# Weight quantisation with one block per partition and SBUF-to-SBUF placing, in place of transposed tiles

**Profile.** The page is one execution under the profiler, slowest core; times in us unless marked ns, Lnnn a source line. Parts: engine busy times, 40 slices in busy tenths (PEclk is TensorE's granted clock), DMA queues, the critical chain, the costliest instruction groups (busy, mean ns, idle before and its releaser), DMA issues.

```text
span 297.3 us, 3366 instructions; the slowest of 8 cores (279.0 to 297.3 us)
## 1 busy us (share of the span) xinstructions
PE 253.9 (85%) x1127; PEld 188.8 (64%) x1127; DVE 187.7 (63%) x348; ACT 117.8 (40%) x207; POOL 134.1 (45%) x113
## 2 busy tenths in 40 slices
PE   4768999999677979999869957989798999789874
PEld 1555778889645449999744423447466887567651
DVE  1043533443757675667784899756956799997641
ACT  2112633344333125333332223344656678437610
POOL 2760342224435103322458419323944698565810
PEclk9995555555795988888868876688868888889999
DMA  6999799311209000011011100469952365360000
GB/s 167 301 322 324 201 267 321 115 37 35 71 30 281 1 0 0 2 36 37 4 27 44 46 0 0 142 212 284 299 198 73 125 241 195 117 255 0 2 0 36
DMA packets 8720, 36.05 MB, mean 121 GB/s; under 512 B 1344, under 2 KB 3360, under 8 KB 6144
## 3 DMA queue, kind: packets, MB, share of 16 engines
q1 hardware_dynamic: 6304, 26.68, 28.2%
q0 software_dynamic: 2400, 9.16, 9.8%
HBM read 34.87 MB, written 0.97 MB: 121 GB/s over the span
## 4 chain that ended last, share of the span: by engine, by line
PE 52%; DVE 16%; issue 11%; POOL 10%; ACT 4%; DMA 3%; another core or an unknown queue 2%; SPq 0%; POOLq 0%; DVEq 0%; ACTq 0%
PE ps L432 15%; PE ps L457 6%; PE ps L502 5%; PE ps L442 5%; PE ps L427 5%; PE ps L476 5%; PE ps L516 4%; POOL wo_lo L356 4%; PE ps L691 3%; POOL AT L347 3%; DMA wkv<-in_wkv 3%; POOL weights L339 2%; PE ps L463 2%; POOL wq_lo L356 1%
## 5 line engine op out<-in xcount | busy, mean ns | idle before, releaser
L329 POOL TENSOR_TENSOR Q<-U,u_sc 128x512 f32<-128x512 f32 (+1 forms) x29 | 30.7, 1058 | 85.0 <-ACT U L748 85.0
L935 DVE TENSOR_REDUCE u_bm<-ps 128x32 f32<-128x512 f32 (+2 forms) x34 | 22.4, 657 | 25.2 <-PE ps L457 24.5
L748 ACT ACTIVATE U<-U 128x512 f32<-128x512 int32 (+1 forms) x29 | 18.3, 630 | 45.6 <-DVE U L952 45.6
L476 PE MATMUL ps<-ident,Q 128*128 128x128 f32 (+1 forms) x132 | 25.6, 328 | 3.7 <-DVE Q L960 2.2
L432 PE MATMUL ps<-AT,up_area 128*128 128x128 f32 (+1 forms) x176 | 25.4, 308 | 0.0
L476 PEld LDWEIGHTS ps<-ident,Q 128*128 128x128 f32 (+1 forms) x132 | 20.3, 171 | 7.7 <-DVE Q L960 3.0
L432 PEld LDWEIGHTS ps<-AT,up_area 128*128 128x128 f32 (+1 forms) x176 | 24.4, 220 | 0.0
L347 POOL TENSOR_TENSOR AT<-wkv,maskT 128x512 f32<-128x512 f32 x8 | 13.8, 1719 | 19.6 <-ACT wkv L886 19.6
L952 DVE TENSOR_TENSOR U<-ps,u_rs 128x512 int32<-128x512 f32 (+2 forms) x34 | 22.4, 659 | 0.0
L463 PE MATMUL ps<-idle 128*128 128x512 bf16 x36 | 16.8, 525 | 6.1 <-ACT down_area L760 4.1
L983 DVE TENSOR_REDUCE mx<-ps 128x4 f32<-128x512 f32 x8 | 5.5, 692 | 25.6 <-PE ps L502 25.6
(11 more groups left out here) (171 smaller groups left out, 564.8 us busy)
## 6 DMA issues: line engine op xcount, KB each, us to landing
attn_area<-in_wq SPq DMA_DIRECT2D x6, 1024.0 KB, 6.6
attn_area<-in_wo SPq DMA_DIRECT2D x6, 1024.0 KB, 6.8
down_area<-in_wq SPq DMA_DIRECT2D x3, 1024.0 KB, 7.0
down_area<-in_wo SPq DMA_DIRECT2D x3, 1024.0 KB, 6.1
kv_area<-in_wk SPq DMA_DIRECT2D x1, 2048.0 KB, 14.6
kv_area<-in_wv SPq DMA_DIRECT2D x1, 2048.0 KB, 22.3
wkv<-in_wkv SPq DMA_DIRECT2D x1, 512.0 KB, 7.7
h_transposed<-weights SPq DMA_DIRECT2D x2, 256.0 KB, 2.3
```

Of the source, the lines that this page charges most:

```text
L329: pool.tensor_tensor(blocks(Q[0:rows, n % NQ, 0:w]), blocks(U[0:rows, n % NV, 0:w]), bcast(usc[0:rows, n % NV, 0:w // BLK], BLK), ALU.mult ...
L476: last = pe.transpose(unit_out_bank[0:w, i * P:i * P + rows], Q[0:rows, n % NQ, at:at + w], ident[0:rows, 0:rows])
L935: dve.tensor_reduce(of_unit(n, ubm), blocks(bank), AX.X, ALU.max, apply_absolute_value=True).then_inc(S["unit_max"], 1)
```

**Starting point.**

| what | us |
|---|---|
| three runs: median, lowest, highest | 296.51, 295.94, 301.95 |
| the profiled execution, span of its slowest core (7) | 297.3 |
| spans of the other cores | 279.0 to 296.9 |
| busy: PE, DVE, ACT, POOL | 253.9, 187.7, 117.8, 134.1 |
| first score product of the first attention starts | 23.3 |
| its output values are ready, in VectorE | 77.1 |
| quantised x is turned by TensorE | 108.8 |
| last store of hidden values is issued | 148.0 |
| first set of hidden values is quantised in VectorE | 177.4 to 186.2 |
| down product of ffn_0 ends | 196.6 |

**Reference program.**

```python
x = x + cross_attention_0(layernorm(x), ctx)             # 32 heads of 16, 8 key heads
x = x + ffn_0(layernorm(x))                              # below
x = x + cross_attention_1(layernorm(x), ctx, mask)       # 32 heads of 128, rotary, tanh cap
return x + block_dequantised_linear(layernorm(x)) + bias

def _int4_block_qdq(w):                                  # blocks of BLK = 16 along the inner axis
    wb = w.reshape(out, C // BLK, BLK)
    s = jnp.maximum(jnp.max(jnp.abs(wb), axis=-1, keepdims=True) / 7.0, 1e-08)
    q = jnp.round(jnp.clip(wb / s, -8.0, 7.0)) * s
def ffn_0(x):                                            # H = 512, I = 1376, SELECT = 128
    A, g = _quant_act(x, ri_in, SELECT)                  # fp8 blocks of 16, columns reordered by ri_in
    h = silu(A @ _quant_w(w_gate, ri_in).T * g) * (A @ _quant_w(w_up, ri_in).T * g)
    Am, gm = _quant_act(h, ri_mid, SELECT)               # the largest |h| is wanted before any block
    return Am @ _quant_w(w_down, ri_mid).T * gm
```

**Patch.** The quantised weights of ffn_0 no longer pass through TensorE and PSUM. w_gate and w_up are stacked on the host so that 16 gathers put each block's 16 elements on one partition, along the free axis (`WG`, 128 partitions x 16 x 2 x 344). VectorE takes the block maxima in four parts of four gathers each and joins them, then inverses and quotients over 1,376 elements at a time, as steps between the quads; ScalarE and GpSimd, or VectorE, multiply back. 64 DMAs from SBUF to SBUF (32 partitions each) then place the result as the products want it (`place`). w_down is gathered by rows as before; 44 DMAs lay it out in blocks (`lay`), VectorE and GpSimd quantise it in three sets, and 48 DMAs place it (`place_down`). The activations' columns are ordered to match (`across`). The key and value products of the second attention move into slots 5 to 8 of the quads, since their weights now lie in the area that the placed weights take; these weights are loaded at the start, with no wait for the gathers. The functions of a unit on all engines (`unit_in`, `unit_out` and the rest, shown above) are gone.

```diff
+def over(ap, n):
+    return ap.unsqueeze(1).broadcast_to([ap.shape[0], n, ap.shape[1]])
+
+
+def across(ap):
+    return ap.rearrange("p (e b) -> p b e", e=BLK)
...
+OG = 4
+NG = I0 // OG
+EC = BLK // KC
+BR = [32, 32, 22]
+NR = len(BR)
+ND = D // OG
+
+
+GU = [("part", 0, 0)] + [step for c in range(1, KC) for step in (("part", 0, c), ("join", 0, c))]
+N_MAX = len(GU)
+GU += [step for m in range(2) for step in
+      [("scale", m, 0)] + [("inverse", m, h) for h in range(2)]
+      + [("whole", m, c) for c in range(KC)] + [("back", m, c) for c in range(2, KC)]]
+DN = [(kind, r, 0) for r in (2, 1, 0) for kind in ("max", "scale", "inverse", "whole") + (("back",) if r != 1 else ())]
+N_GU = len(GU)
+STEPS = GU + DN
+TILES = [(m, r) for m, c in ((0, 0), (0, 1), (1, 0), (0, 2), (1, 1), (1, 2)) for r in range(c * KC, min((c + 1) * KC, MT))]
...
+                def place(m, first):
+
+                    sp.wait_ge(S["gu_back_pool" if first == 0 else "gu_back_dve"], 2 * (m + 1))
+                    for o in range(OG):
+                        for e in range(EC):
+                            sp.dma_start(Wup[e * 32:(e + 1) * 32, m, first:first + 2, o * NG:(o + 1) * NG],
+                                         WG[o * 32:(o + 1) * 32, first * EC + e:(first + 2) * EC:EC, m]).then_inc(gu_placed[m], 16)
+
+                def lay(r):
+
+                    for i in range(r * KC, min((r + 1) * KC, MT)):
+                        f, w = IT[i]
+                        to = i % KC * (P // BLK)
+                        for o in range(OG):
+                            sp.dma_start(WD[o * 32 + to:o * 32 + to + w // BLK, r], Wrows[0:w, i, o * ND:(o + 1) * ND]).then_inc(dn_laid[r], 16)
+
+                def place_down(r):
+
+                    sp.wait_ge(*((S["dn_back_pool"], 1) if r == 1 else (S["dn_back_dve"], 1 + (r == 0))))
+                    for o in range(OG):
+                        for e in range(EC):
+                            sp.dma_start(Wdown[e * BR[r]:(e + 1) * BR[r], r, :, o * ND:(o + 1) * ND],
+                                         WD[o * 32:o * 32 + BR[r], r, e:BLK:EC]).then_inc(dn_placed[r], 16)
...
+                sp.wait_ge(S["kp_psum"], 2)
+                sp.wait_ge(S["v1_psum"], 2)
+                place(0, 2)
+                place(0, 0)
+                place(1, 2)
+                place(1, 0)
+                sp.wait_ge(S["y0_psum"], 1)
+                for i in range(0, 2):
+                    load(i)
+                sp.wait_ge(gu_placed[0], GU_PLACED)
+                sp.wait_ge(gu_placed[1], GU_PLACED)
+                sp.wait_ge(S["rows_loaded"], 16 * MT)
+                for r in (2, 1, 0):
+                    lay(r)
+                for r in range(NR):
+                    sp.wait_ge(dn_laid[r], DN_LAID[r])
+                place_down(2)
+                place_down(1)
+                store(0)
+                place_down(0)
+                store(1)
+                store(2)
...
+                def back(m, c):
+
+                    x = WG[:, c * EC:(c + 1) * EC, m]
+                    pool.wait_ge(S["gu_float"], 2 * m + c + 1)
+                    pool.tensor_tensor(x, x, over(wsc[:, m], EC), ALU.mult).then_inc(S["gu_back_pool"], 1)
...
+                for e in range(BLK):
+                    gather(WG[:, e].rearrange("p m n -> p (m n)"), t["w_gu"], index_in[:, e:e + 1], gu_loaded[e // EC])
...
-                for s in range(BY_POOL + 1):
-                    if s == POOL_AT["norm"]:
-                        deviation(1)
-                    unit(s)
-                    if s < MT:
-                        w = IT[s][1]
-                        gather(Wdown[0:w, s], t["w_down"], ri_mid[0:w, s:s + 1], S["down_loaded"])
+                for m in range(MT):
+                    w = IT[m][1]
+                    gather(Wrows[0:w, m], t["w_down"], ri_mid[0:w, m:m + 1], S["rows_loaded"])
+                back(0, 0)
+                back(0, 1)
+                deviation(1)
+                back(1, 0)
+                back(1, 1)
+                pool.wait_ge(S["dn_float"], 1)
+                pool.tensor_tensor(WD[:, 1], WD[:, 1], over(dsc[:, 1], BLK), ALU.mult).then_inc(S["dn_back_pool"], 1)
...
+                def keys(job):
+                    pe.wait_ge(S["wk1_loaded"], 16)
+                    product(psK(job), lambda k: CT[:, k], lambda k: wk1[:, k, job * D:(job + 1) * D], KC).then_inc(S["kp_psum"], 1)
+
+                def values(half):
+                    pe.wait_ge(S["wv1_loaded"], 16)
+                    if half:
+                        pe.wait_ge(S["kr_ready"], 1)
+                    product(psV1(half), lambda k: CT[:, k], lambda k: wv1[:, k, half * D:(half + 1) * D], KC).then_inc(S["v1_psum"], 1)
...
                 for n in range(QUADS + 2):
                     if n < QUADS:
                         scores(n)
-                    unit(n)
+                    keep_clock(idle_bank, IDLE_BY_QUAD)
+                    if n in KEYS_AT:
+                        keys(KEYS_AT.index(n))
+                    if n in VALUES_AT:
+                        values(VALUES_AT.index(n))
                     if 1 <= n <= QUADS:
                         turn_weights(n - 1)
...
+                pe.wait_ge(gu_placed[0], GU_PLACED)
+                for m, r in TILES:
+                    if (m, r) == (1, 0):
+                        pe.wait_ge(gu_placed[1], GU_PLACED)
+                    tile_product(m, r)
+                for c in reversed(range(len(sets))):
+                    gathered(c)
...
+                    w = EC * BR[c]
+                    pe.wait_ge(dn_placed[c], DN_PLACED[c])
                     pe.wait_ge(S["hat_ready"], len(sets) - c)
-                    for i in range(a, b):
-                        w = IT[i][1]
-                        last = pe.matmul(psY1, AT[0:w, i], Wdown[0:w, i], start=c == len(sets) - 1 and i == a, stop=c == 0 and i == b - 1)
+                    for k in range(KC):
+                        last = pe.matmul(psY1, AT[0:w, c * KC + k], Wdown[0:w, c, k], start=c == len(sets) - 1 and k == 0, stop=c == 0 and k == KC - 1)
...
+                def whole_float(m, c):
+
+                    x = WG[:, c * EC:(c + 1) * EC, m]
+                    act.wait_ge(S["gu_whole"], m * KC + c + 1)
+                    act.activation(x, x.bitcast(I32), ACT.Copy).then_inc(S["gu_float"], 1)
...
+                flat = lambda x: x[:].rearrange("p m n -> p (m n)")
+
+                def step(i):
+
+                    kind, m, c = STEPS[i]
+                    if i >= N_GU:
+                        step_down(kind, m)
+                    elif kind == "part":
+                        out = flat(wrs if c else wbm)
+                        dve.wait_ge(gu_loaded[c], 16 * EC)
+                        if c > 1:
+                            dve.wait_ge(S["gu_max"], 2 * c - 1)
+                        dve.tensor_reduce(out, WG[:, c * EC:(c + 1) * EC].rearrange("p e m n -> p (m n) e"), AX.X, ALU.max,
+                                          apply_absolute_value=True).then_inc(S["gu_max"], 1)
+                    elif kind == "join":
+                        dve.wait_ge(S["gu_max"], 2 * c)
+                        dve.tensor_tensor(flat(wbm), flat(wbm), flat(wrs), ALU.max).then_inc(S["gu_max"], 1)
+                    elif kind == "scale":
+                        dve.wait_ge(S["gu_max"], N_MAX)
+                        dve.tensor_scalar(wsc[:, m], wbm[:, m], 1.0 / INT4_MAX, LEAST, ALU.mult, ALU.max).then_inc(S["gu_scale"], 1)
+                    elif kind == "inverse":
+                        cols = slice(c * NG // 2, (c + 1) * NG // 2)
+                        dve.wait_ge(S["gu_scale"], m + 1)
+                        dve.reciprocal(wrs[:, m, cols], wsc[:, m, cols]).then_inc(S["gu_inverse"], 1)
+                    elif kind == "whole":
+                        x = WG[:, c * EC:(c + 1) * EC, m]
+                        dve.wait_ge(S["gu_inverse"], 2 * (m + 1))
+                        dve.tensor_tensor(x.bitcast(I32), x, over(wrs[:, m], EC), ALU.mult).then_inc(S["gu_whole"], 1)
+                    else:
+                        x = WG[:, c * EC:(c + 1) * EC, m]
+                        dve.wait_ge(S["gu_whole"], m * KC + c + 1)
+                        dve.tensor_tensor(x, x.bitcast(I32), over(wsc[:, m], EC), ALU.mult).then_inc(S["gu_back_dve"], 1)
+
+                def step_down(kind, r):
+
+                    x, n = WD[:, r], NR - r
+                    if kind == "max":
+                        dve.wait_ge(dn_laid[r], DN_LAID[r])
+                        dve.tensor_reduce(dbm[:, r], x.rearrange("p e n -> p n e"), AX.X, ALU.max,
+                                          apply_absolute_value=True).then_inc(S["dn_max"], 1)
+                    elif kind == "scale":
+                        dve.wait_ge(S["dn_max"], n)
+                        dve.tensor_scalar(dsc[:, r], dbm[:, r], 1.0 / INT4_MAX, LEAST, ALU.mult, ALU.max).then_inc(S["dn_scale"], 1)
```

(120 more changed lines are left out.)

364 lines of the change are left out of this document (101 added, 263 removed).

**After the run.** The edit cost 22.6% of the run time.

The kernel takes 363.15 us (median of four runs, 361.0 to 364.24) where the kernel before took 299.23 us in the same comparison. The ratio is 1.2265, with a 95% interval of 1.2202 to 1.2328; it compares fast runs alone, and two of the four runs of the kernel before (301.95 and 308.1 us) were slow ones, so it is above the ratio of the two medians. The kernel is slower, far above the range of 289 to 324 us.

The account below looks back on a forecast made before the run. Bound by TensorE in the attention quads at half clock and a serial chain behind: value product 84 us, last stores 164, layer end 202 against 196.6; +5 us, another 3 for packets, gives 304 us, 289 to 324 in 8 of 10.

Parts of the forecast that it names:

- the price of an issue: SyncE's queue: 0.43 us per issue, 0.47 from SBUF; 64, 44 and 48 issues take 30, 21 and 22.5 us.
- packets of 512 bytes may land slower than they are issued: DMA landings: such packets were put at another 3 us on top of the +5 us.
- The end of the second value product: Attention quads: this product, before which nothing may be placed, ends near 84 us.
- The waits: VectorE between the quads' softmax steps: blocks until gathers land at 40 to 43 us, holding the third quad about 8 us.
- The four key and value products: TensorE in the quads: 4.2 us each at half clock, 16.8 us for four.
- Landings and loads between the groups: SyncE's chain of issues: some 6 us of landings between the groups.
- The tail: After the last stores: eleven gathers, last set's quantisation and down product, about 38 us with landings.
- The part behind it: Behind the layer's down product: the 100 us there stay.
- The count of tiles: Removed PSUM trips: 32 tiles, saving some 11.7 us over the quads.
- The way to a faster kernel: Quads at full TensorE clock: second value product near 68 us, chain about 16 us earlier, kernel 288 us; faster 0.17.

**Why the prediction was wrong.**

**The main cause.** The change makes 156 small DMAs from SBUF to SBUF out of work that TensorE and PSUM did before, issues all of them from one queue, and puts the stores of the hidden values, on which the second half of ffn_0 waits, behind them. One queue takes 0.63 to 0.88 us for each on the average of a group, so they hold it for 113.5 us. The 92 of them for w_down, with the quantisation between them, stand ahead of the stores: with these DMAs and that quantisation left out, cores that start alike ended at 288 us instead of 343 to 349 us. That is nearly the whole loss on such cores, as the kernel before ends at 279 to 297 us.

They hold the stores up in two ways. On the slowest core TensorE ends the gate and up products at 156.9 us. VectorE's program has the quantisation of w_down ahead of the hidden values and waits in it for the layout, 30.1 us ahead of its first pass, so the last hidden values are written at 198.8 us. Then the placing DMAs stand ahead of the last store in the queue, for another 22.5 us. No run took one of the two away alone.

**The step that failed: the price of an issue.** The prediction named this queue as the chain, and took 0.43 us from a load out of DRAM and 0.47 us from one store of 48 KB. For 64 + 44 + 48 issues that gave 30 + 21 + 22.5 = 73.5 us; measured were 40.8 + 38.8 + 33.9 = 113.5 us. These 40 us are two thirds of the error. Some 30 of them are the price of an issue: 0.63 us for a DMA of 32 partitions, 0.66 for a layout DMA, 0.86 for one of 22 partitions, from one issue to the next. The 0.04 us between two issues are in this, and were not in the 0.43 us. The two durations that it was taken from were of issues of another kind, and nothing in them showed that they carry over. This price is not the transfer. With half the bytes in every DMA the three placing groups kept their time to 0.01 us (40.81, 23.88 and 10.03 us), and with half the partitions to 0.06 us. With the same DMAs spread over two queues, each queue went on at 0.64 us per issue while gate and up were placed, the last store came 27 us earlier, and the kernel took 336.0 us. Why such an issue costs 0.63 us and not 0.43 is open.

The other 10 of the 40 us are time in which the queue stood still within the layout, where for 22 us a DMA took 1.12 us, against 0.65 us at the end. With half the bytes 6.8 us of that were gone. The prediction had this as "packets of 512 bytes may land slower than they are issued", at 3 us.

**The end of the second value product: 84 us predicted, 99.6 us measured.** Only behind this product may anything be placed. On core 7, one of the four whose first quad starts without the wait told below, it ended at 86.9 us, within 3 us of the forecast. The waits came out near the forecast too: VectorE waited for the gathers (0.48 and 5.18 us), and with the 5 MB of loads held back until the gathers had landed the placing began at 80.8 instead of 87.0 us, so these loads cost 6.2 us, forecast as 8. The four key and value products took 5.46 + 3.43 + 3.43 + 3.45 = 15.8 us, where 16.8 were forecast; this agreement is luck. The 4.20 us in the trace of before, which the prediction took for both key products near full clock, are one product of eight instructions, at a granted clock of 0.81. It then expected half clock, at which such a product would take 6.9 us (an estimate, twice 3.43 us). Three of the four ran at full clock, and the two mistakes cancel. There was no term either for VectorE's four passes of maxima, 4.8 us each, between two quads' softmax steps, only for their wait for the gathers.

What was missing on the slowest core is a wait ahead of the first quad, 5 to 21 us on cores 0 to 3 and 19.9 us there; it made 12.7 us of this term. Holding back the loads didn't remove it (18.1 us on the same core). Its cause is open.

**Landings and loads between the groups: 6 us predicted, 8.1 us measured** (121.6 us from the first issue to the last store, less 113.5). That step held.

**The tail held.** From the last store to the end of the down product 38 us were forecast and 39.0 us measured, against 48.6 before. That it is shorter because the units' work is gone from VectorE, GpSimd and TensorE there is argued and not tested. The part behind it takes 102.1 us, forecast as unchanged at 100. The count of tiles was given as 32 and is 34; the sum used only those in the quads.

**The way to a faster kernel did not come.** It needed the full clock in the quads, a second value product that ends near 68 us, and issues at their pitch. The slowest core got the full clock only from 81 us on, and core 7 from 69 us on, for the last quads:

```profile
45.00:70.00 25.00, 18.37 (x52) 11.98 (x52) 24.75 (x15) 5.00 (x15) 0.00 (x0) 0.50 0.37 126
...
70.00:81.00 11.00, 9.69 (x24) 5.77 (x24) 10.75 (x11) 7.00 (x16) 4.48 (x2) 0.50 0.00 0
81.00:100.00 19.00, 19.00 (x81) 11.26 (x80) 16.32 (x14) 5.54 (x14) 3.10 (x1) 1.00 0.01 2
```

(View by windows: stretch, length, busy us of TensorE, its weight loads, VectorE, ScalarE and GpSimd with numbers of instructions, granted clock, DMA share, GB/s.) From 45 to 70 us it is VectorE that is busy nearly all the time, 24.75 of 25 us, and TensorE that waits; from 81 us on it is TensorE that is never idle, at full clock. So the first quads of the kernel after are held by VectorE, and not, as the prediction had it, by TensorE at half clock.

Of the 59 us between the predicted and the measured time, 30 are the price of an issue, 7 the standing still in the layout beyond the 3 us forecast, 16 the late second value product (of them 12.7 the unexplained wait), 2 the landings, and 3 the tail and what follows; the last us is rounding and the difference between device time and the profiled span.

**What to carry to other kernels.**

Count the DMAs on a queue and price them by an issue of the same kind, not by a load that happens to be in the trace; where there is none, give the term a range that goes up to twice the known one, since a chain of 156 multiplies the error. Moving data in many small DMAs is paid in the issuing queue first: a second queue helped here until the transfers came in its way, and smaller DMAs didn't help. Fewer and larger ones should, as twice the bytes cost the queue nothing more, but no run tried them. And what the next stage waits for has to come ahead of work that can wait, in every engine's program and not only in the queue: here the stores ahead of the placing could have saved 22.5 us at most (an estimate, from the last hidden values at 198.8 us to the last store at 221.3 us), as the hidden values themselves stood behind the quantisation of w_down on VectorE.

**What the hardware showed that I had not expected.**

**DMAs of 22 partitions cost the queue more than larger ones of 32.** Two groups of 16 placements of w_down differ only in their partitions, 22 and then 32. Timeline of SyncE's queue, kernel after:

```profile
185.49 13.69 SPq L308 DMA_DIRECT2D down_area<-raw_area  x16
```

```profile
199.23 10.15 SPq L308 DMA_DIRECT2D down_area<-raw_area  x16
```

The smaller DMAs cost 0.86 us each and the larger ones 0.64 us. With half the partitions in every DMA, so 11 and 16, the first group still took

```profile
164.63 13.65 SPq L308 DMA_DIRECT2D down_area<-raw_area  x16
```

so the price doesn't go by the number of partitions. The trace's records of semaphore increments count 12 for each DMA of 22 or 11 partitions, 16 for each of 32 or 16, 9 for each layout DMA of 8 partitions, and 5 for each of 4. The Trainium skill, "DMA: Bandwidth & Descriptors", section "Why a DMA increments its semaphore by 16 and not by 1", says that such a DMA runs on the largest number of engines, at most 16, that divides the slowest dimension of both sides, and that the issuing sequencer writes what is missing to 16 itself. The counts agree: 11 engines and one more write, 16, 8 and one, 4 and one. But this extra write can't by itself be the 0.22 us: the layout DMAs have it too, and when nothing is in their way they cost 0.65 us (8 partitions) and 0.59 us (4). What makes the 0.86 us is open.

**VectorE slowed by GpSimd.** The normalised x took 3.30 us once and 0.60 us the other time in the same kernel; in the slow case GpSimd was multiplying the weights back. Timeline of core 7:

```profile
99.25 6.30 POOL L385 TENSOR_TENSOR raw_area<-raw_area,w_sc 128x1376 f32<-128x1376 f32 x2
99.31 3.30 DVE L903 TENSOR_SCALAR xh<-X,mv,rstd 128x512 f32<-128x512 f32 x1 [0.47 <-POOL rstd L379]
```

The Trainium skill, "Advanced Engine Details and Errata", section "VectorE Performance Modes", says that VectorE's second SBUF port is shared with GpSimd, so that GpSimd's instructions and those of VectorE that use both ports can block each other. The trace fits this: VectorE's instruction begins with the first of two multiplications of 3.15 us and ends 0.2 us after that one. In a quad of the same core a TENSOR_SCALAR of 128x4 took 2.26 us, 0.17 us otherwise, again while GpSimd multiplied. Which ports these instructions use the trace doesn't show.

**A wait that goes by the die.** On cores 0 to 3 of the kernel after, and in other runs on cores 4 to 7, ScalarE and VectorE wait ahead of the first quad for increments of TensorE whose records come up to 20 us after its instructions. The kernel before has a shorter one: on its slowest core, 7, ScalarE waited 6.25 us and VectorE 2.97 us there. On the die with these waits some of the trace's records of DMA landings are missing, most of them from the first 50 us; each core of it has 2984 to 3063 such records in the kernel after, and 3320 or 3321 on the other die. Whether the wait would be there in an execution that is not profiled can't be told from these runs, and what causes it is open.
